# Attention order set anew on three engines, EPS added on VectorE, the first expert tiles and the last batch in one list, and the last pair's second product halved

**Profile.** One profiled execution on the slowest core, in us unless ns is written; L12 is line 12 of the kernel. 1 busy time (PEld: TensorE's weight loads), 2 busy tenths in 40 slices (PEclk: granted clock), 3 DMA queues, 4 the chain that ended last, 5 costly groups with the idle time before them and its releaser, 6 DMA issues.

```text
span 355.9 us, 8737 instructions
## 1 busy us (share of the span) xinstructions
PE 333.6 (94%) x2658; PEld 270.9 (76%) x2659; DVE 256.5 (72%) x712; ACT 188.6 (53%) x333; POOL 124.5 (35%) x132
## 2 busy tenths in 40 slices
PE   8999999989989994999999999999999999999970
PEld 4556766757657873888788888989899898989860
DVE  4257889979878968888988766567667675767650
ACT  2489979958977981364233444334434353534400
POOL 6009211471382380346334233331323324131322
PEclk9999999999998998999999999999999999999995
DMA  7996965494685244343444623432334243343212
GB/s 238 370 325 194 319 219 177 150 310 121 217 285 150 61 137 138 56 92 91 63 66 63 84 35 44 61 47 47 46 58 65 34 61 46 46 60 49 29 17 29
DMA packets 51112, 41.82 MB, mean 117 GB/s; under 512 B 28541, under 2 KB 46526, under 8 KB 50942
## 3 DMA queue, kind: packets, MB, share of 16 engines
q1 hardware_dynamic: 40798, 27.36, 27.5%
q0 software_dynamic: 7872, 11.77, 18.4%
q10 hardware_dynamic: 2400, 2.13, 1.9%
HBM read 22.28 MB, written 13.86 MB: 102 GB/s over the span
## 4 chain that ended last, share of the span: by engine, by line
PE 68%; issue 12%; POOL 12%; DVE 3%; DMA 2%; ACT 1%; POOLq 1%; SPq 0%; ACTq 0%
PE o_ps L817 25%; PE s_ps L799 12%; PE t_ps L799 11%; POOL rows L523 9%; PE s_ps L644 5%; PE o_ps L663 4%; PE proj L631 4%; PE proj L610 2%; PE o_ps L577 1%; POOL rstd L510 1%; PE t_ps L654 1%; DMA out<-y,xm 1%; PE proj L678 1%; PE proj L618 1%; POOL out L555 1%
## 5 line engine op out<-in xcount | busy, mean ns | idle before, releaser
L555 POOL DMA_INDIRECT out<-y,xm x39 | 61.5, 1577 | 124.2 <-DVE y L1720 113.0
L817 PE MATMUL o_ps<-w2h,gh 128*128 x312 | 85.7, 275 | 2.6 <-DVE gl L1695 2.6
L817 PE MATMUL o_ps<-w2h,gl 128*128 x312 | 85.7, 275 | 0.0
L817 PE MATMUL o_ps<-w2l,gh 128*128 x312 | 85.7, 275 | 0.0
L1036 ACT ACTIVATE g<-s_ps,b_sb,down 128x256 f32<-128x256 f32 (+1 forms) x100 | 45.3, 519 | 74.2 <-PE s_ps L799 73.6
L1693 DVE TENSOR_SCALAR gh<-g,up 128x512 f16<-128x512 f32 x78 | 38.7, 496 | 34.1 <-ACT g L1036 32.8
L1036 ACT ACTIVATE g<-t_ps,b_sb,down 128x256 f32<-128x256 f32 (+1 forms) x92 | 42.2, 527 | 38.2 <-PE t_ps L799 37.6
L1695 DVE SCALAR_TENSOR_TENSOR gl<-g,up,gh 128x512 f16<-128x512 f32 x78 | 58.7, 752 | 2.8
L799 PE MATMUL s_ps<-xT,w1h 128*128 128x256 f16 (+1 forms) x400 | 51.4, 252 | 0.8 <-DMA xT<-rows 0.8
L799 PE MATMUL t_ps<-xT,w1h 128*128 128x256 f16 (+1 forms) x368 | 48.6, 255 | 0.6 <-issue 0.6
L523 POOL DMA_INDIRECT rows<-send,place x32 | 36.8, 1149 | 27.7 <-DVE place L1329 19.4
(11 more groups left out here) (230 smaller groups left out, 485.6 us busy)
## 6 DMA issues: line engine op xcount, KB each, us to landing
staged<-W2T SPq DMA_DIRECT2D x8, 1024.0 KB, 7.6
staged<-W1T SPq DMA_DIRECT2D x7, 1024.0 KB, 6.0
rows<-send POOLq DMA_DIRECT2D x8, 260.0 KB, 4.8
x_own<-x SPq DMA_DIRECT2D x2, 512.0 KB, 4.7
w2l<-W1T SPq DMA_DIRECT2D x1, 1024.0 KB, 10.3
out<-x_own ACTq DMA_DIRECT2D x2, 512.0 KB, 5.1
b_sb<-b SPq DMA_DIRECT2D x1, 1024.0 KB, 4.8
out<-y,xm POOLq DMA_INDIRECT x39, 3.9
```

The lines of the kernel that those rows point to most:

```text
L555: pool.indirect_dma_start(out=out, out_offset=bass.IndirectOffsetOnAxis(ap=xm[:, t % MB, r, META - 1:META].bitcast(I32), axis=0), in_=y2[: ...
L817: i = nc.tensor.matmul(y_ps[n % 2][:, 0:D], l[:, t % 2, m, r * P:(r + 1) * P], w[:, bass.ds(e, 1), m * D:(m + 1) * D].rearrange("p a n -> ...
```

**Starting point.**

| | before |
|---|---|
| median of 3 runs | 357.96 us (357.96 to 358.94) |
| the profiled execution's own time | 357.63 us |
| its span in the profile | 355.9 us |
| TensorE (PE) busy | 333.6 us (94%) |
| VectorE (DVE) busy | 256.5 us (72%) |
| ScalarE (ACT) busy | 188.6 us (53%) |
| GpSimd (POOL) busy | 124.5 us (35%) |
| TensorE idle, waiting for VectorE's xn (L1104), in 3 places | 3.4 us |
| TensorE idle, waiting for VectorE's gl (L1695), in 1 place | 2.6 us |
| mean granted TensorE clock | 0.978 |

**Reference program.**

```python
# x: (4, 512, 256), ctx: (4, 512, 192); 8 experts of 1024, top 2, float32
def _layernorm(x, axis=-1, eps=1e-05):
    m = jnp.mean(x, axis=axis, keepdims=True)
    v = jnp.var(x, axis=axis, keepdims=True)
    return (x - m) / jnp.sqrt(v + eps)
...
    # xattn(image_features = layernorm(x), text_features = ctx)
    scores = jnp.einsum('bqh,bkh->bqk', query, key) * scale
    weights = jax.nn.softmax(scores, axis=-1)
    attended = jnp.einsum('bqk,bkh->bqh', weights, value)
...
    # ffn(layernorm(x + attended))
    logits = jnp.einsum('bsh,eh->bse', x, Wr)
    probs = jax.nn.softmax(logits, axis=-1)
    top_v, top_i = jax.lax.top_k(probs, K)
    top_v = top_v / jnp.sum(top_v, axis=-1, keepdims=True)
    for e in range(E):
        w_e = jnp.sum(jnp.where(top_i == e, top_v, 0.0), axis=-1)
        h = jnp.einsum('bsh,mh->bsm', x, W1[e]) + b1[e]
        h = jax.nn.gelu(h, approximate=False)
        y = jnp.einsum('bsm,hm->bsh', h, W2[e]) + b2[e]
        out = out + y * w_e[..., None]
```

**Change tried.** The addition of EPS goes from GpSimd (`rsqrt`) to VectorE (`add_eps`). The calls of the attention stage stand in another order on TensorE, ScalarE and VectorE. On TensorE the two groups of dummy products (`keep_warm` with WARM2 = 5 and WARM3 = 6) go away. The last batch, the first two expert tiles and the last batch's routing form one written list, in which a tile's two products are called bank by bank. The last pair's first product is called in two parts around the second product of the tile before it, and its second product goes half by half over the two outputs of 128 rows.

```diff
--- before.py
+++ after.py
-            roots = [0]
             def rsqrt(which, b, var, done):
                 pool.wait_ge(var, b + 1)
-                roots[0] += 1
-                nc.gpsimd.tensor_scalar(vare[:, which, b * QT:(b + 1) * QT], mv[:, which, b * QT:(b + 1) * QT, 1],
-                                        EPS, None, ALU.add).then_inc(eps_added, 1)
-                pool.wait_ge(eps_added, roots[0])
                 nc.gpsimd.tensor_tensor(rstd[:, which, b * QT:(b + 1) * QT], vare[:, which, b * QT:(b + 1) * QT],
                                         half[:, b * QT:(b + 1) * QT], ALU.pow).then_inc(done, 1)
...
+            b = 0
             fold()
-            pe.wait_ge(wv_in, 32)
-            pe.wait_ge(ones_row, 2)
             values(0, range(0, 1))
-            pe.wait_ge(consts, 1)
-            keep_warm(WARM2)
             turn_x(0)
             values(0, range(1, 3))
-            pe.wait_ge(qb_ready, 1)
             queries(0)
-            values(0, range(3, KT))
-            pe.wait_ge(b1q_ready, 1)
-            b = 0
+            values(0, range(3, 4))
             scores(b, 0)
             add_all(0)
             scores(b, 1)
             scores(b, 2)
             turn_probs(b, 0)
+            scores(b, 3)
             turn_probs(b, 1)
-            scores(b, 3)
             attend(b, 0)
             attend(b, 1)
...
                 logits(b - 1)
                 attend(b, 0)
                 turn_probs(b, 1)
+                turn_probs(b, 2)
                 scores(b, 3)
-                turn_probs(b, 2)
                 turn_x(b + 1)
                 attend(b, 1)
                 queries(b + 1)
                 turn_probs(b, 3)
                 attend(b, 2)
+                ranks(b - 1)
                 add_all(2 * b + 1)
-                ranks(b - 1)
                 attend(b, 3)
...
-            pe.wait_ge(tables_ready, 1)
-            now = expert(0)
-            pe.wait_ge(low_ready, 2 * FIRST_E - 1)
-            for piece in range(2 * MC):
-                hidden(0, now, piece)
-            for t in range(NTILES):
-                then = None
-                if t == 1:
-                    for m in range(MC):
-                        second(t, now, 0, m)
-                    logits(B - 1)
-                    keep_warm(WARM3, h_ps[GROUPS[MINI] % 4])
-                if t + 1 < NTILES:
-                    if t + 1 == MINI:
-                        pe.wait_ge(tables_ready, 2)
-                        pe.wait_ge(low_ready, UNITS - 1)
-                    if t + 1 == FIRST_LATE:
-                        pe.wait_ge(tables_ready, 3)
-                    then = expert(t + 1)
-                    for piece in range(2 * MC):
-                        hidden(t + 1, then, piece)
+            def firsts(t, e, s):
+                if t == 0:
+                    pe.wait_ge(low_ready, 2 * FIRST_E - 1)
+                if t == MINI:
+                    pe.wait_ge(low_ready, UNITS - 1)
+                for piece in range(2 * s * chunks(t), 2 * (s + 1) * chunks(t)):
+                    hidden(t, e, piece)
+            def seconds(t, e, r, s):
                 if t == 0:
                     pe.wait_ge(low_ready, 2 * FIRST_E)
                 if t == MINI:
                     pe.wait_ge(low_ready, UNITS)
-                for r in range(halves(t) if t != 1 else 0):
-                    for m in range(MC):
-                        second(t, now, r, m)
-                if t == 0:
-                    turn_normal(B - 1)
-                if t == 1:
-                    ranks(B - 1)
+                for m in range(s * chunks(t), (s + 1) * chunks(t)):
+                    second(t, e, r, m)
+            b = B - 1
+            scores(b, 0)
+            scores(b, 1)
+            turn_normal(b - 1)
+            add_all(2 * b)
+            scores(b, 2)
+            turn_probs(b, 0)
+            logits(b - 1)
+            turn_probs(b, 1)
+            scores(b, 3)
+            attend(b, 0)
+            turn_probs(b, 2)
+            attend(b, 1)
+            ranks(b - 1)
+            add_all(2 * b + 1)
+            turn_probs(b, 3)
+            attend(b, 2)
+            attend(b, 3)
+            e0 = expert(0)
+            firsts(0, e0, 0)
+            firsts(0, e0, 1)
+            e1 = expert(1)
+            firsts(1, e1, 0)
+            seconds(0, e0, 0, 0)
+            firsts(1, e1, 1)
+            seconds(0, e0, 0, 1)
+            turn_normal(b)
+            seconds(1, e1, 0, 0)
+            seconds(1, e1, 0, 1)
+            e2 = expert(2)
+            logits(b)
+            firsts(2, e2, 0)
+            firsts(2, e2, 1)
+            firsts(2, e2, 2)
+            firsts(2, e2, 3)
+            ranks(b)
+            now = e2
+            for t in range(MINI, LAST - 1):
+                if t + 1 == FIRST_LATE:
+                    pe.wait_ge(tables_ready, 3)
+                then = expert(t + 1)
+                for s in range(groups(t + 1)):
+                    firsts(t + 1, then, s)
+                for r in range(halves(t)):
+                    for s in range(groups(t)):
+                        seconds(t, now, r, s)
                 now = then
+            then = expert(LAST)
+            firsts(LAST, then, 0)
+            firsts(LAST, then, 1)
+            for s in range(groups(LAST - 1)):
+                seconds(LAST - 1, now, 0, s)
+            firsts(LAST, then, 2)
+            firsts(LAST, then, 3)
+            for k in range(2):
+                for r in range(2):
+                    seconds(LAST, then, r, 2 * k)
+                    seconds(LAST, then, r, 2 * k + 1)
         @block.scalar
         def _(act):
...
+            take_turned(b, 3)
             high(u + 1)
-            take_turned(b, 3)
+            load_gelu()
             high(u + 2)
             high(u + 3)
+            e1 = expert(1)
+            e0 = expert(0)
+            gelu(0, 0, e0)
+            gelu(0, 1, e0)
+            gelu(1, 0, e1)
             store(b)
...
+            def aggregate(which, b):
+                dve.wait_ge((stats1_ready, stats2_ready)[which], QT * (b + 1))
                 for q in range(QT):
                     i = nc.vector.bn_aggr(mv[:, which, QT * b + q, :], stats[:, which, QT * b + q, :])
-                i.then_inc(done, 1)
+                mark("moments", i)
+            def add_eps(which, b):
+                after("moments")
+                tiles = slice(QT * b, QT * (b + 1))
+                nc.vector.tensor_scalar(vare[:, which, tiles], mv[:, which, tiles, 1], EPS, None,
+                                        ALU.add).then_inc((ln_var, ln2_var)[which], 1)
...
+            ln2_moment(b, 3)
+            early_rows()
+            aggregate(1, b)
             early_ats()
-            split(0, 1, now)
+            e0 = expert(0)
+            low(u + 1, 1)
+            add_eps(1, b)
+            low(u + 2, 0)
+            split(0, 0, e0)
+            split(0, 1, e0)
+            e1 = expert(1)
             early_done()
-            ln2_apply(B - 1)
-            low(UNITS - 2, 0)
-            low(UNITS - 2, 1)
-            for t in range(NTILES):
-                if t:
...
+            ln2_apply(b)
+            low(u + 2, 1)
+            split(1, 0, e1)
+            split(1, 1, e1)
+            rows_high(b)
+            low(u + 3, 0)
+            low(u + 3, 1)
+            gate(0)
+            route_top(b)
+            rows_low(b)
+            route_less(b)
+            result(0, 0, e0)
+            route_first_at(b)
+            route_first8(b)
+            route_first_one(b)
+            route_others(b)
+            route_gap(b)
+            e2 = expert(2)
+            route_second_at(b)
+            route_second_rank(b)
+            route_second8(b)
+            route_second_one(b)
+            split(2, 0, e2)
+            route_chosen(b)
+            split(2, 1, e2)
+            gate_sum(b)
+            split(2, 2, e2)
+            place_next(b)
+            gate_first(b)
+            place_picks(b)
+            gate_second(b)
+            place_sums(b)
+            gate(1)
+            result(1, 0, e1)
+            split(2, 3, e2)
+            before, now = e1, e2
+            for t in range(MINI, LAST - 1):
+                if t > MINI:
                     result(t - 1, halves(t - 1) - 1, before)
...
-                if t == 1:
-                    gate_sum(B - 1)
-                    place_next(B - 1)
-                    gate_first(B - 1)
-                    place_picks(B - 1)
-                    gate_second(B - 1)
-                    place_sums(B - 1)
-                results_begin(t)
+                if t + 1 == FIRST_LATE:
+                    dve.wait_ge(tables_ready, 3)
+                then = expert(t + 1)
+                for s in range(groups(t + 1)):
+                    split(t + 1, s, then)
...
-            result(NTILES - 1, halves(NTILES - 1) - 1, before)
+            result(LAST - 2, halves(LAST - 2) - 1, before)
+            then = expert(LAST)
```

(156 more changed lines are left out.)

266 lines of the change are left out of this document (80 added, 186 removed).

**Predicted.** TensorE, busy 333.6 of 355.9 us, was taken to set the time. Savings of 3.8 us between attention and experts, 1.4 at the end and 0.6 in attention sum to 5.8, so 352.2 us, range 348.5 to 356.6.

**Outcome.** New time over old: 0.979, so faster.

The changed kernel takes 350.26 us (median of 9 runs, 349.83 to 351.72) against 357.96 us before (10 runs, 356.81 to 359.27): 7.7 us less, a ratio of 0.979 with a 95% interval of 0.977 to 0.981.

A forecast was written before the change was run, and what follows sets the result against it.

The forecast's parts named there:

- Between attention and experts: TensorE's waits, dummy products and half-clock loss between these stages, together 7.1 us, of which 3.8 us was counted as won.
- the wait of 2.56 us for tile 1's split: TensorE's wait before the experts: one weight split fewer ahead of it on VectorE should take away most of it.
- the half clock goes with the waits: TensorE at 140 to 142 us: its clock's loss of 1.3 us after the waits should mostly go.
- the wait for the layernorm: TensorE's 1.99 us wait for the last batch's second layernorm: stays for the most part, only 0.3 us goes.
- The dummy products: TensorE between attention and experts: 1.24 us spent on dummy products, which the new list should mostly take away.
- The end: Last pair's first-half scatter: its wait for the earlier scatter's landing goes with the single tile's product called earlier, 1.4 us.
- Attention: Attention stage: EPS off GpSimd and the new order give some 0.6 us more.
- The way to the other side: Late tiles wait for the last batch's rows if routing doesn't move forward, or new attention waits: about 359.5 us; slower, chance 0.07.

**Why the prediction was right, and which of its terms were not.**

The forecast was 352.2 us, between 348.5 and 356.6; measured were 350.26 us against 357.96 us before, 7.7 us won instead of 5.8.

**The main cause** is VectorE's new order in the last batch and the first two expert tiles. Its largest effect lies behind the root of the last layernorm: VectorE does one weight split of 1.2 us fewer between that layernorm and the split of tile 1, so TensorE waits less for the split, and the stretch at half clock that stood behind this wait, ahead of the logits, goes with it. Two kernels show it that both have the new attention and the old lists of TensorE and ScalarE in this stretch: with VectorE's old list the logits start at 141.34 us, with its new one at 138.25 us. Of these 3.1 us, 1.2 are the weight split and 2.5 the half clock (6 us long in the one trace, absent in the other), less 0.6 for a later layernorm; the scatters start at the same time in both. The kernels took 356.1 and 351.3 us; the second has the new end too, which is worth 1.2 us. The removal agrees in sign: with only VectorE's list of the last batch as before the changed kernel took 357.7 us, as long as before the change, though part of that is a mismatch of the lists, as the squares of a weight were then waited for 2.2 us. So VectorE's list makes 3.1 to 3.5 of the 7.7 us. Attention makes 1.8 to 2.0, the end 1.2, and about 1.1 us need the other engines' new lists of this stretch. The sum takes the parts as independent, which they are only roughly, and the size of the clock's part comes from one trace of each kernel.

The 3.8 us by which the scatters of batch 2 came earlier in the changed kernel have other causes for the most part: 1.0 us was won in the batches 0 to 2, 1.7 us is a stretch at half clock at 112 to 116 us that the trace of the kernel before has and that of the changed one has not, and 1.0 us is VectorE's order of the places (from the products for the ranks to the first scatter 1.9 instead of 2.9 us). The stretch was also absent with the new order in the batches 0 to 2 alone, where the list of the last batch is the old one. Why it was there in one trace and not in the others is open, so that part of the lead isn't shown to be the change's doing.

**Between attention and experts, 3.8 us forecast.** The prediction said that the wait of 2.56 us for tile 1's split mostly goes with one weight split fewer ahead of it. This was right: 0.38 us is left, and with that weight split put back it was 2.04 us. It said that the half clock goes with the waits. Ahead of the logits this was right: the half clock stood there behind the wait of 2.56 us in the kernel before and behind 2.04 us in the one with the weight split put back, and not in the changed kernel, nor with only its end undone, nor with TensorE's old list of the first tiles. That it stays away because the wait is shorter rests on these traces alone. Behind the logits the profiled execution of the changed kernel had a new stretch, at 140 to 143 us. It cost next to nothing: a kernel that differs only in its end had the full clock there, waited instead, and was 0.2 us ahead at the next pair and level at the last product.

The step that failed is the wait for the layernorm, which was to stay for the most part, with only the EPS step of 0.3 us gone, since GpSimd's scatters end when they end. It took the start of the scatters as fixed. They began at 117.1 instead of 120.9 us, the root at 128.8 instead of 133.3 us, and the wait of 1.99 us went altogether. With the new order in the batches 0 to 2 and EPS on VectorE alone it was 0.66 us already. The prediction also did not see that tile 0's second product, called earlier, would wait 1.8 us for its split. The sum of 3.8 us is near what the runs give for this stretch, 4.2 to 4.7 us, but in part by luck: the layernorm's wait was left out of it, and the dummies, which were worth nothing, were in it.

**The dummy products, 1.2 us, were counted among what is won.** For the six ahead of the first pair this was wrong: with them back and TensorE's order of the first tiles as before, the kernel took 349.7 us, no longer than without. The first pair's products started at 139.52 us behind the dummies and at 139.51 us without them in a kernel where TensorE waited instead. TensorE's order bank by bank is worth nothing either, as the logits moved by 0.3 us only; VectorE and GpSimd set the time of the logits.

**The end, 1.4 us forecast.** The mechanism was right and the size nearly: with the end alone put back the kernel took 351.4 us, 1.2 us more. The scatter of the last pair's first half had waited for the landing of the single tile's scatter, 4.6 us from start to start, and the single tile's product now comes 2.6 us earlier against the last one. The halving has a price that the forecast left out: both halves finish 1.3 us apart, and the second scatter still stands 1.9 us behind the first on GpSimd.

**Attention, 0.6 us forecast.** Mis-sized: the start, the batches 0 to 2 and EPS on VectorE made 1.8 us when added alone and cost 2.0 us when taken away alone. About 0.6 us are there at the first scores, where the five dummy products are gone, and 1.0 us at the transposes of batch 2's second layernorm. Where the rest is made isn't settled, as in the traces compared the absent half clock at 112 to 116 us hides it. How much of it is EPS was not measured apart; its direct share is 0.34 us for each root.

**The way to the other side** was that the late tiles' rows, which came just in time before, would not move forward. They did: batch 3's scatters began 7.2 us earlier, more than the 6.5 us of TensorE's first late product, and the wait of 0.84 us for the rows went too. That the routing's logits and places are in the same list made that likely, and the forecast had it so.

**What to carry to other kernels.**

Where a short step of one engine (here a root of 1.2 us) stands in another's work queue behind a row of DMA issues, look for what releases the first of these: the root started 11.5 to 12.4 us behind the first of the eight scatters in every trace here. But ask whether the engine that sets the time gains by it: with the order of the batches 0 to 2 alone the layernorm came 3.2 us earlier and the kernel took only 1.8 us less. Ask in which order an in-order engine reaches the work that others wait for, and put long work that nobody waits for yet into its idle time ahead of a wait and not behind it. When a diff moves several lists at once, price each engine's list apart, and compare two kernels that differ in this list alone: a list undone under the others' new ones makes waits of its own. And before a difference of two traces is booked as a gain, check the granted clock in both, and whether a later wait takes it back.

**What was not expected of the hardware.**

The stretch at half clock doesn't follow the idle time closely. The granted clock was 0.50 at 140 to 142 us in the changed kernel, where TensorE had been busy 1.82 of 2 us and 1.59 of 2 us just before; it was 1.00 there in the profile of the kernel that differs only in its end, which had the same waits up to 138 us and was busy 1.25 of 2 us before. Nor does it have to cost time: both kernels reached their last product within 0.1 us of each other. The Trainium skill (TensorE: Matmul & The Clock Gate, section What's actually happening) gives two levels, 1.2 GHz idle and 2.4 GHz busy. By that, the trace agrees on the levels (0.50 and 1.00 granted); why it fell in one run and not in the other is open.

VectorE's old list of the last batch under the others' new ones made TensorE wait 6.0 us for ranks, squares and tile 0's split; the changed kernel has 2.3 us of such waits ahead of the last layernorm, and the kernel before none.
